# ScalarE reads a pair's softmax denominators from PSUM itself, two steps earlier, and VectorE copies one bank instead of two

## What was changed

ScalarE's ln reads bank 1 of `psO` directly and writes to `oc`. It stands behind the exp of step 1 of the next pair (it was step 3), and waits for TensorE's last attend of the pair and for the normalization of the pair before. VectorE copies bank 1 only for the pairs with its own reciprocal. TensorE's first attend into bank 1 waits for the ln instead of the second copy. In blocks 1 to 3 the exp(-x) moves from step 5 to step 3 and the product from step 6 to step 4; in block 0 both stay at step 3.

```diff
+def oc_count(m):
+
+    return m + 1 + max(0, m - (8 * NC - 9))
...
                 if t == 0 and s > 0:
-                    tensor.wait_ge(v_oc, 2 * (NPAIR * c + p) - 1 + bank)
+                    last = NPAIR * c + p - 1
+                    if bank == 0:
+                        tensor.wait_ge(v_oc, oc_count(last))
+                    elif reciprocal_on_dve(last):
+                        tensor.wait_ge(v_oc, oc_count(last) + 1)
+                    else:
+                        tensor.wait_ge(a_den, last + 1)
...
         def log_den(m):
             den = oc[:, 512:1024]
-            scalar.wait_ge(v_oc, 2 * m + 2)
-            scalar.activation(den, den, AF.Ln, bias=zeroc[:, 0:1], scale=1.0).then_inc(a_den, 1)
+            scalar.wait_ge(pe_av, step_of(m // NPAIR, m % NPAIR, 4 * (m // NPAIR) + 3) + 1)
+            if m >= 1:
+                scalar.wait_ge(v_norm, m)
+            scalar.activation(den, psO[:, 512:1024], AF.Ln, bias=zeroc[:, 0:1], scale=1.0).then_inc(a_den, 1)
...
+            if t == 1 and s > 1 and not reciprocal_on_dve(NPAIR * c + p - 1):
+                log_den(NPAIR * c + p - 1)
             if t == 3 and s > 3 and not reciprocal_on_dve(NPAIR * c + p - 1):
-                log_den(NPAIR * c + p - 1)
-            if t == (5 if c else 3) and s > 3 and not reciprocal_on_dve(NPAIR * c + p - 1):
                 inverse_den(NPAIR * c + p - 1)
...
             vector.tensor_copy(oc[:, 0:512], psO[:, 0:512]).then_inc(v_oc, 1)
-            vector.tensor_copy(oc[:, 512:1024], psO[:, 512:1024]).then_inc(v_oc, 1)
+            if reciprocal_on_dve(m):
+                vector.tensor_copy(oc[:, 512:1024], psO[:, 512:1024]).then_inc(v_oc, 1)
...
                 vector.wait_ge(a_rec, a_recs(m))
+                vector.wait_ge(v_oc, oc_count(m))
...
-            if t == (NORM_T if reciprocal_on_dve(NPAIR * c + p - 1) else 6 if c else 3) and s > 3:
+            if t == (NORM_T if reciprocal_on_dve(NPAIR * c + p - 1) else 4 if c else 3) and s > 3:
                 normalize(NPAIR * c + p - 1)
```

More of the change, by code:

```diff
@@ L851, in unload @@
             vector.tensor_copy(oc[:, 0:512], psO[:, 0:512]).then_inc(v_oc, 1)
-            vector.tensor_copy(oc[:, 512:1024], psO[:, 512:1024]).then_inc(v_oc, 1)
+            if reciprocal_on_dve(m):
+                vector.tensor_copy(oc[:, 512:1024], psO[:, 512:1024]).then_inc(v_oc, 1)
         def reciprocals(m, part):
             lo = 512 + 128 * part
-            vector.wait_ge(v_oc, 2 * m + 2)
+            vector.wait_ge(v_oc, oc_count(m) + 1)
             vector.reciprocal(oc[:, lo:lo + 128], oc[:, lo:lo + 128]).then_inc(v_rec, 1)
```

## What the kernel has to compute

```python
# x: (8, 2048, 1024) float32, 16 heads of 64; xn = layernorm(x)
q, k, v = split(xn @ w_qkv)            # half of the heads: rotary q, k
scores = q @ k.T * 64 ** -0.5 + bias   # causal, half of the heads with distance decay
out = softmax(scores) @ v              # exp(scores) @ v, over the row sums of exp(scores)
s = out @ w_o
gate = softmax(xn @ gate_w.T)
f = xn @ weight.T + lora(xn, gate) / 16
y = x + s * silu(f)
```

## The kernel as it stood

| | before |
|---|---|
| profiled execution, its own time | 622.12 us |
| span of its slowest core | 620.6 us (cores 617.2 to 620.6) |
| TensorE matmul busy | 556.3 us, 90% |
| VectorE busy | 353.2 us, 57% |
| ScalarE busy | 370.0 us, 60% |
| VectorE's copy of bank 1 (L852) | 31 times, 21.1 us |
| ScalarE's ln (L659) | 23 times, 16.6 us, idle before it 18.6 us |
| ScalarE's exp(-x) (L664) | 23 times, 16.6 us |

### Profiler output for the unedited kernel

The page is one execution under the profiler, slowest core; times in us unless marked ns, Lnnn a source line. Parts: engine busy times, 40 slices in busy tenths (PEclk is TensorE's granted clock), DMA queues, the critical chain, the costliest instruction groups (busy, mean ns, idle before and its releaser), DMA issues.

```text
span 620.6 us, 14705 instructions; the slowest of 8 cores (617.2 to 620.6 us)
## 1 busy us (share of the span) xinstructions
PE 556.3 (90%) x5152; PEld 262.5 (42%) x5152; DVE 353.2 (57%) x682; ACT 370.0 (60%) x460; POOL 70.7 (11%) x152
## 2 busy tenths in 40 slices
PE   1887898999999999999989999999999999997793
PEld 0444444444444444444334444444444444443241
DVE  6547878876765433343442246747574846564556
ACT  2212443346777778888868776656665765675450
POOL 2201111111111120110101010010101010101014
PEclk9998999999999999999999999999999999999898
DMA  8999632250100000025052012222222262110003
GB/s 185 166 215 186 145 68 53 52 120 2 35 20 18 18 1 2 3 35 103 2 91 49 1 38 68 75 72 71 71 71 72 71 224 87 39 37 6 0 2 137
DMA packets 27434, 42.01 MB, mean 68 GB/s; under 512 B 16722, under 2 KB 16850, under 8 KB 26852
## 3 DMA queue, kind: packets, MB, share of 16 engines
q1 hardware_dynamic: 24448, 28.84, 16.1%
q0 software_dynamic: 2016, 11.03, 10.9%
q10 hardware_dynamic: 900, 1.21, 0.7%
HBM read 40.03 MB, written 8.39 MB: 78 GB/s over the span
## 4 chain that ended last, share of the span: by engine, by line
PE 70%; DVE 11%; issue 9%; ACT 6%; DMA 2%; DVEq 1%; ACTq 0%; SPq 0%
PE psF L436 39%; PE psO L553 16%; PE psS L527 10%; ACT P L676 5%; PE psS L533 4%; PE psF L437 1%; DMA QO<-x 1%; DVE rot L771 1%; DMA tgT<-tg 1%; DVE oc L852 1%; DVE wv L800 1%; DVE oc L857 1%; DVE VA L750 1%; DVE stats L733 1%; DVE stats L734 1%
## 5 line engine op out<-in xcount | busy, mean ns | idle before, releaser
L676 ACT ACTIVATE P<-psS,biasc 128x1024 bf16<-128x1024 f32 (+1 forms) x320 | 298.1, 981 | 126.9 <-PE psS L527 63.4
L436 PE MATMUL psF<-xnT,wqk 128*64 128x512 bf16 x512 | 127.8, 391 | 6.3 <-DVE QO L781 1.9
L437 PE MATMUL psF<-xnT,wqk 128*64 128x512 bf16 x512 | 128.2, 392 | 0.0
L527 PE MATMUL psS<-QO,KT 64*128 64x512 bf16 (+3 forms) x640 | 103.8, 352 | 18.1 <-ACT P L676 17.0
L997 POOL TENSOR_SCALAR_AFFINE_SELECT P<-P 128x256 bf16<-128x256 bf16 x128 | 55.2, 441 | 512.4 <-ACT P L676 512.1
L553 PE MATMUL psO<-P,VA 128*64 128x512 bf16 (+3 forms) x636 | 111.6, 349 | 0.3 <-DVE oc L851 0.2
L553 PE MATMUL psO<-P,ones 128*64 128x512 bf16 (+3 forms) x636 | 109.8, 349 | 0.6 <-DVE oc L852 0.6
L436 PEld LDWEIGHTS psF<-xnT,wqk 128*64 128x64 bf16 x512 | 51.5, 112 | 66.6 <-issue 31.7
L436 PE MATMUL psF<-wqk,xnT 128*64 128x512 bf16 x256 | 65.2, 381 | 5.8 <-DVE wv L800 3.8
L527 PEld LDWEIGHTS psS<-QO,KT 64*128 64x128 bf16 x640 | 28.1, 93 | 89.3 <-issue 80.8
L437 PE MATMUL psF<-wqk,xnT 128*64 128x512 bf16 x256 | 65.5, 383 | 0.0
(11 more groups left out here) (109 smaller groups left out, 660.2 us busy)
## 6 DMA issues: line engine op xcount, KB each, us to landing
wv<-x SPq DMA_DIRECT2D x12, 512.0 KB, 3.6
y<-wv SPq DMA_DIRECT2D x24, 256.0 KB, 2.4
QO<-x SPq DMA_DIRECT2D x8, 512.0 KB, 7.4
KT<-x SPq DMA_DIRECT2D x8, 512.0 KB, 6.4
wqk<-w_qk POOLq DMA_DIRECT2D x8, 512.0 KB, 22.6
wv<-w_v POOLq DMA_DIRECT2D x2, 1024.0 KB, 25.4
wqk<-w_ffT POOLq DMA_DIRECT2D x1, 2048.0 KB, 15.6
wqk<-w_o POOLq DMA_DIRECT2D x1, 2048.0 KB, 16.1
```

The lines of the kernel that those rows point to most:

```text
L436: tensor.matmul(out[0:64, :], weights[:, 0:64], moving, start=start, stop=stop)
L437: return tensor.matmul(out[64:128, :], weights[:, 64:128], moving, start=start, stop=stop)
L527: mm = tensor.matmul(psS[:, lo + pre:lo + 512], KT[rows, kt:kt + 128], QO[rows, q + pre:q + 512], start=True, stop=not decay)
L676: scalar.activation(dst[:, :, pre:512], src[:, :, pre:512], AF.Exp, bias=biasc[:, 0:1], scale=0.125).then_inc(a_exp, 1)
```

## Expected

TensorE was taken to bound the kernel, standing still between 60 and 355 us only for late evictions or exps. 622.1 - 2.3 - 1.3 = 618.5 us, put at 619.0 us for other waits, range 616.3 to 621.8 us.

## Timing with the edit

Faster: a run takes 0.8% less time than it did.

The changed kernel took 617.5 us (median of 4 runs, 616.78 to 617.95) against 622.32 us (median of 4 runs, 621.76 to 623.28) for the kernel before in the same runs: a ratio of 0.992, with a 95% interval of 0.9903 to 0.9937. The profiled execution took 617.27 us; the spans of its cores are 611.3 to 615.7 us.

A forecast was written before the change was run, and what follows sets the result against it.

The forecast's parts named there:

- main cause: First block: VectorE is the late engine; its copy of the denominators stands ahead of evictions TensorE waits for, setting 3.9 us.
- The first block's term: First block: the copy is 4.3% of the 90 us chain, 3.9 us; 60% of it gained, 2.3 us.
- The second block was put at zero: Second block: TensorE hardly waits there, so no gain was forecast.
- The third block's term: Third block: ln and exp(-x), 0.72 us each, move earlier; a third of TensorE's 3.9 us exp waits gained, 1.3 us.
- the filler would hide the exp of step 2 behind the ln: Third block: the exp of step 2, 0.16 us idle before, comes later behind a 0.72 us ln; filler hides this.
- One statement: First block: the ln no longer stands 2.79 us idle waiting for VectorE's copy.
- The reserve for new waits: Whole kernel: something of the gain turns into other waits, so 618.5 us became 619.0 us.
- The way to the slow side: Second and third blocks: early ln delays exps, 0.2 us at each of 15 boundaries, no first-block gain: 625 us; slower 0.06.

## Review

### Why the prediction was right in its direction and short in its size

The forecast was 619.0 us, from 616.3 to 621.8 us, with a chance of 0.72 for faster; 617.5 us was measured, against 622.3 us before. The direction held because its main cause was the right one. The size was off in four terms: the first block gained 1.3 us more than forecast and the second 0.9 us more, the third 0.6 us less, and 0.5 us kept back for new waits was not needed. The three blocks together gained 5.2 us in the median core, where 3.1 us in all was forecast. The slowest core's time carries a scatter besides: the cores reach their first exp up to 3.3 us apart. That it came out 1.5 us from the forecast, and not 2.1, is chance.

**The main cause, shown.** In the first block (the first 512 queries) VectorE is late, and its copy of the denominators stood in its queue ahead of the evictions of TensorE's filler. Without the copy the first block took 98.07 us instead of 101.68 (median core). With VectorE's time alone given back, as an idle product of 688 ns in each copy's place that nothing reads or waits for, it took 101.54 us again, while the second and third blocks kept all that they had gained. That product restores VectorE's time, and not the copy's read of PSUM; the 0.1 us by which the block stays under its old time is all that is left for such a rest. TensorE's waits for evictions between 60 and 150 us went with it: 6.7 us before, 2.6 after, 5.9 with the idle product.

**The first block's term was mis-sized.** The step was: 4.3% of 90 us of the chain is 3.9 us, and 60% of it is gained since evictions behind will partly wait for TensorE instead, 2.3 us. 3.6 us was measured, some 93% of the copy's share of the chain. The discount had no row behind it. With the starts of the same matmuls in both kernels set side by side, TensorE's filler starts 0.67 to 0.81 us sooner at each of the five places where it had waited for an eviction, as much as a copy (0.68 us) or a little more: nothing of the copy's time was lost there. VectorE had been busy 25 of each 30 us from 60 to 120 us.

**The second block was put at zero, and gave 0.86 us.** The step was that TensorE hardly waits there. It did wait, for the very copies that its first attend of a pair needs: 0.6 us in three waits for the second copy, that of the denominators, and 0.2 us in one for the first. The profile page had both. By the starts of the matmuls the three waits for the second copy had cost 1.1 us, 0.36 to 0.38 each; the change took that copy away. First attends into bank 0 come another 0.3 us earlier in all, for which the cause stays open, and a new wait for an exp takes 0.57 us back. That VectorE's time is not the cause here is shown by the idle product, under which this block stayed at 93.22 us.

**The third block's term was too large, and half of its reason fell.** The step was that a third of 3.9 us, 1.3 us, would be gained by moving ln from step 3 and exp(-x) from step 5 to the beginning of the pair. 0.70 us was gained. It is exp(-x) (with the product behind it), moved from step 5 to step 3, that brings it: with both back at their later steps the block took 127.65 us, against 126.71 in the changed kernel and 127.41 before. The ln at step 1, without that move, made it 0.24 us slower than before. The step that the filler would hide the exp of step 2 behind the ln was thus nearly right: the cost that it named is real but small, 0.29 us at one boundary of this block.

**One statement was wrong without harm.** The forecast counted it as a relief that the ln no longer stands idle for the copy (2.79 us at one boundary). ScalarE's idle time ahead of the ln rose, from 18.6 to 28.7 us, 28.5 us of it in seven waits for the product of the pair before, which frees `oc`. TensorE's waits for an exp in the first block rose by 0.2 us only (1.8 to 2.0), and with the idle product, where the ln is as early and waits on the same product, that block's gain was gone. So neither the old wait nor the new one was worth more than a few tenths.

**The reserve for new waits was not needed.** The sum was 618.5 us, and half a microsecond was added for waits that would appear elsewhere. The last block and the end were 0.4 us shorter, not longer, within what differs between cores (257.8 to 260.5 us before).

**The way to the slow side exists, and is small here.** It was that the ln, now ahead of the exps of a pair's first steps, makes TensorE wait for them. With the early places but with the ln still reading VectorE's copy, the kernel took 636.38 us: the second block took 106.04 us instead of 94.08. The direct read of PSUM removes nearly all of it: in the changed kernel TensorE has one listed wait for an exp in that block, of 0.4 us, which puts its matmuls 0.57 us later. The two halves of the change therefore act in different blocks: VectorE's shorter queue gives the first block its gain, and the direct read keeps the early ln from costing the second and third blocks theirs.

### What to carry to other kernels

Where an engine off the average bottleneck is late in one stage, take its instruction's share of the chain of that stage as the gain (93% of it came here), and discount it only if the rows show that engine idle behind it. An earlier place for an instruction on a strictly ordered engine is only as early as its input: move it together with its source, and check both against the timeline. When an instruction is removed, look up every wait in the profile that names it as releaser, also the ones of 0.2 us; here such a wait was worth 0.38 us.

### What the runs showed that was not expected

With the early places and both copies kept, the second block grew by 12.0 us in the median core, though the listed waits of TensorE for an exp in it add up to 7.0 us. The starts of the same matmuls there and in the kernel before settle the sum: the waits put the matmuls 8.7 us later, more than their listed idle time, and the clock takes 3.4 us. Windows of that kernel (busy of PE, PEld, DVE, ACT and POOL, then the granted clock, DMA share, GB/s):

```profile
168.00:173.00 5.00, 3.23 (x26) 1.24 (x22) 4.17 (x10) 2.78 (x4) 0.00 (x0) 1.00 0.02 4
173.00:178.00 5.00, 4.91 (x30) 2.13 (x32) 0.00 (x0) 3.27 (x6) 0.81 (x2) 0.66 0.01 3
```

In the first five microseconds TensorE was busy for 3.23 us, with a wait of 0.98 us for an exp in them and one of 0.61 us at their end. Then the granted clock was 0.66 in the mean over five microseconds, and a filler matmul took 0.63 us there:

```profile
173.78 0.63 PE L436 MATMUL psF<-xnT,wqk 128*64 128x512 bf16 x1
```

against 0.38 us at full clock. The Trainium skill, "TensorE: Matmul & The Clock Gate", Part 1: The HAM clock gate, tells of two levels, 1.2 and 2.4 GHz, chosen by how busy the engine has lately been; a mean of 0.66 as a mixture of the two agrees with the trace. Each such drop costs 1.7 us. Core 1 had the same two waits at this place and its granted clock stayed at 1.00 (165 to 180 us). Five cores had two of them in the second block, and three cores (1, 3 and 5) had one, and on these the block took 104.4 us instead of 106.0 to 106.1. Neither the kernel before nor the changed one shows such a drop in its second and third block, where their granted clock is 1.00 in each window of 25 or 30 us.

The time until the first exp differed between cores by 2.8 us before and 3.3 us after (34.8 to 37.6 us, 35.2 to 38.5 us), more than the second and third blocks gain together. Some cores of the changed kernel also met the low clock early: on core 3 the granted clock was 0.76 between 38 and 45 us, in the first pair of heads, where core 0 had 1.00 (35 to 42 us). Cores 3 and 5 took 11.0 us for that pair and the others 9.4. The first block took them 99.4 us, and the others 97.7 to 98.1. The time of the slowest core thus carries a scatter that the durations of the second and third blocks, equal to 0.07 us on eight cores, don't have.
